# Layer 0 as one program by quarters, block-diagonal values in layer 2, a scatter that adds into the output

## What was changed

- Layer 0 is one phase. `x` and the transposed context arrive by quarters, the bias of the output projection is added by a product of TensorE, and the residual, the second norm, the gate and the third norm run by quarters, interleaved. The lower halves of the weights are all made on GpSimd. The shared expert uses two banks for each of its products where it used three.
- Layer 2's attention: the values lie block-diagonally, 34 columns for a head and two sequences, prepared on GpSimd during layer 1's FFN together with the clears and loads of the keys; the running maxima are kept in rows as an upper and a lower half and broadcast by two rounded (fp32r) products; the normalised value is centred ahead of the division.
- Clears of GpSimd stand behind the norm in layer 1's and layer 3's attention. In layer 1's FFN the last conversion of the context for layer 3 goes from GpSimd to ScalarE, and the scales of the quantization take fewer steps.
- Layer 3's FFN: the shared result is stored to the output first, and the routed rows are scattered with an addition in DRAM.

```diff
 # layer 0
-def layer0_attention(k):
-def layer0_ffn(k):
+def layer0(k):
...
-            nc.vector.tensor_tensor(k.lo["down0"][:, :], col["down0"], k.hi["down0"][:, :], ALU.subtract)
+            for name in SPLIT[0:4]:
+                lower(name)
+            biased(0)
+            biased(1)
+            norm_rate(k, pool, ln1, 0)
+            biased(2)
+            norm_rate(k, pool, ln1, 1)
+            biased(3)
+            norm_rate(k, pool, ln2, 0)
+            norm_rate(k, pool, ln1, 2)
...
+            def residual(q):
+                dve.wait_ge(o_bank, q + 1)
+                for j, t in enumerate(tiles(q)):
+                    i = V.scalar_tensor_tensor(res[:, t, :], ps[4 + q][:, j * P:(j + 1) * P], k.poison[:, t:t + 1],
+                                               k.h[:, t, :], ALU.add, ALU.add)
+                i.then_inc(res_done, 1)
+                dve.wait_ge(res_done, q + 1)
+                norm_stats(k, dve, ln1, q, res)
...
+            residual(0)
+            residual(1)
+            merged(0)
+            residual(2)
+            merged(1)
+            residual(3)
+            merged(2)
+            merged(3)
...
+            attend(0)
+            for q in range(1, NQ):
+                attend(q)
+                project(q - 1)
+            project(NQ - 1)
...
-    gates, ups, accs = ps[0:3], ps[3:6], ps[6:8]
+    turn_bank, lg_bank, accs = ps[4], ps[5], ps[6:8]
+    gates, ups = (ps[0], ps[1], ps[4]), (ps[2], ps[3], ps[5])
 # layer 1 attention (layer 3 attention alike)
-            nc.gpsimd.memset(qs[:, :, :], 0.0).then_inc(qs_zero, 1)
+            norm_gpsimd(k, pool, 0)
+            for j in range(2):
+                for q in range(NQ):
+                    i = nc.gpsimd.memset(qs[:, j, q * W:(q + 1) * W], 0.0)
+            i.then_inc(qs_zero, 1)
             nc.gpsimd.memset(vblk[:, :, :, :, :], 0.0).then_inc(qs_zero, 1)
-            norm_gpsimd(k, pool, 3)
 # layer 1 FFN
-            G.tensor_scalar(k.ctx_int3, wide, ROUND, None, ALU.subtract).then_inc(k.ints3, 1)
+            cleared(range(9))
+            pool.wait_ge(k.v_zero, 1)
+            filled(range(9))
...
 # layer 2 attention
-        for b in range(2):
-            r = slice(S * b, S * (b + 1))
-            for h in range(H2):
-                m = nc.tensor.matmul(ps[4 + t % 2][r, h * HV:(h + 1) * HV], k.act_buf[r, t % 2, h * S:(h + 1) * S], v1[r, t, h, :], start=True, stop=True)
+        for h in range(H2):
+            m = nc.tensor.matmul(ps[4 + t % 2][0:S, 2 * h * HV:2 * (h + 1) * HV], k.act_buf[:, t % 2, h * S:(h + 1) * S],
+                                 k.v1[t][:, 2 * h * HV:2 * (h + 1) * HV], start=True, stop=True)
...
-            norm_gpsimd(k, pool, 5)
-            G.memset(ks[:, :, :], 0.0).then_inc(ks_zero, 1)
-            G.memset(v1[:, :, :, HD2:HV], 1.0)
-            G.tensor_copy(v1[:, :, :, 0:HD2], k.ctx[:, :, :].rearrange("p t (h d) -> p t h d", h=H2)).then_inc(v_done, 1)
+            norm_gpsimd(k, pool, 2)
...
-                nc.tensor.matmul(ps[t % 2][:, :], col["same2"], ms[:, t % 2, :, :].rearrange("p h s -> p (h s)"), start=True, stop=False)
+                for i, m in enumerate((max_hi, max_lo)):
+                    nc.tensor.matmul(ps[t % 2][:, :], sel[:, j * P:(j + 1) * P], m[:, g, :, :].rearrange("p h s -> p (h s)"), start=i == 0, stop=False)
 # layer 3 FFN
+            for q in range(NQ):
+                a, b = q * TQ, (q + 1) * TQ
+                sp.wait_ge(s.x, q + 1)
+                sp.dma_start(k.out[0:NTOK, :].rearrange("(t p) d -> p t d", p=P)[:, a:b, :], k.x[:, a:b, :]).then_inc(k.stored, 16)
             sp.wait_ge(returned, 16 * R3)
...
+            pool.wait_ge(k.stored, 16 * NQ)
             for r in range(R3):
                 pool.wait_ge(y_done, r + 1)
-                nc.gpsimd.indirect_dma_start(k.expert_y, bass.IndirectOffsetOnAxis(y_row[:, r:r + 1], 0), rows[:, r, 0:D], None).then_inc(returned, 16)
+                nc.gpsimd.indirect_dma_start(k.out, bass.IndirectOffsetOnAxis(y_row[:, r:r + 1], 0), rows[:, r, 0:D], None, compute_op=ALU.add).then_inc(returned, 16)
...
-                V.scalar_tensor_tensor(k.x[:, a:b, :], back[:, a:b, :], k.tg[:, 7:8], k.x[:, a:b, :], ALU.mult, ALU.add).then_inc(k.x_final, 1)
```

More of the change, by code:

```diff
@@ L181, in setup_after_layer0 @@
     for pack in LATE_PACKS:
+        if pack == "p3":
+            with ExitStack() as rounded:
+                k.sel2, k.max_hi, k.max_lo = (rounded.enter_context(k.nc.sbuf_tensor(n, [P, NT2 * P], mybir.dt.float32r)) for n in ("sel2", "max_hi", "max_lo"))
         add_pack(k, ctx, pack)
@@ L457, in expert_chunks, with norm_sems @@
-def expert_chunks(kind, chunks, gate, up, down):
-    return [(kind,) + tuple(w[:, c * P:(c + 1) * P] for w in (gate, up, down)) for c in range(chunks)]
-def experts_sems(k, tag):
-    s = Names()
-    s.g_bank = k.sem(tag + "_gate")
-    s.u_bank = k.sem(tag + "_up")
-    s.sg = k.sem(tag + "_silu")
-    s.t = k.sem(tag + "_prod")
-    s.down = k.sem(tag + "_down")
-    s.yT = k.sem(tag + "_yT")
-    s.y = k.sem(tag + "_y")
-    s.x = k.sem(tag + "_x")
-    return s
+def norm_sems(k, tag):
+    s = Names()
+    s.stats, s.mv, s.steps, s.rate, s.out = (k.sem(f"ln{tag}_{n}") for n in ("stats", "mv", "steps", "rate", "out"))
+    return s
@@ new lines, in norm_stats, with norm_rate @@
+def norm_stats(k, dve, s, q, src):
+    for t in tiles(q):
+        i = k.nc.vector.bn_stats(out=k.stats[:, t, :], in_=src[:, t, :])
+    i.then_inc(s.stats, 1)
+    dve.wait_ge(s.stats, q + 1)
+    for t in tiles(q):
+        i = k.nc.vector.bn_aggr(out=k.mv[:, t, :], in_=k.stats[:, t, :])
+    i.then_inc(s.mv, 1)
+def norm_rate(k, pool, s, q):
+    G, ALU = k.nc.gpsimd, k.ALU
+    a, b = q * TQ, (q + 1) * TQ
+    pool.wait_ge(s.mv, q + 1)
+    G.tensor_scalar(k.shift[:, a:b], k.mv[:, a:b, 0], -1.0, None, ALU.mult)
+    G.tensor_scalar(k.rstd[:, a:b], k.mv[:, a:b, 1], LN_EPS, None, ALU.add).then_inc(s.steps, 1)
+    pool.wait_ge(s.steps, 2 * q + 1)
+    G.tensor_tensor(k.rstd[:, a:b], k.rstd[:, a:b], k.minus_half[:, a:b], ALU.pow).then_inc(s.steps, 1)
+    pool.wait_ge(s.steps, 2 * q + 2)
+    G.tensor_tensor(k.shift[:, a:b], k.shift[:, a:b], k.rstd[:, a:b], ALU.mult).then_inc(s.rate, 1)
@@ L476, in split_matmul, with norm_apply @@
+def norm_apply(k, act, s, q, src, dst):
+    act.wait_ge(s.rate, q + 1)
+    for t in tiles(q):
+        i = k.nc.scalar.activation(dst[:, t, :], src[:, t, :], k.ACT.Identity, bias=k.shift[:, t:t + 1], scale=k.rstd[:, t:t + 1])
+    i.then_inc(s.out, 1)
 def split_matmul(k, out, weights, moving, start, stop):
@@ new lines, in _, with turned @@
+            for name in SPLIT[0:4]:
+                upper(name)
+            for q in range(NQ):
+                act.wait_ge(h0_bank, q + 1)
+                nc.scalar.copy(k.hT[:, columns(q)], ps[q][:, :]).then_inc(h0_done, 1)
+            for q in range(NQ):
+                act.wait_ge(aT_bank, q + 1)
+                nc.scalar.copy(aT[:, columns(q)], ps[q][:, :]).then_inc(aT_done, 1)
+                if q == 1:
+                    upper("down0")
+            def turned(q):
+                act.wait_ge(h2_bank, q + 1)
+                nc.scalar.copy(k.hT[:, columns(q)], turn_bank[:, :])
+                nc.scalar.copy(hT_hi[:, columns(q)], turn_bank[:, :]).then_inc(x_hi, 1)
@@ new lines, in _, with keys_values @@
+            dve.wait_ge(k.loaded["p0"], 16)
+            V.tensor_copy(k.identb[:, :], col["ident"])
+            def keys_values(j):
+                dve.wait_ge(kv_bank, j + 1)
+                V.tensor_tensor(kv[:, 2 * j:2 * j + 2, :], ps[j][:, :].rearrange("p (t n) -> p t n", t=2),
+                                col["bkv0"][:, None, :].broadcast_to([P, 2, 2 * D]), ALU.add).then_inc(kv_done, 1)
+            for q in range(NQ):
+                dve.wait_ge(x_in[q], 16)
+                norm_stats(k, dve, ln0, q, k.x)
+                if q >= 1:
+                    keys_values(2 * q - 2)
+                    keys_values(2 * q - 1)
@@ new lines, in _ @@
+            keys_values(6)
+            keys_values(7)
+            for j in range(B // 4):
+                dve.wait_ge(ktv_bank, j + 1)
+                V.tensor_tensor(ktv[:, 4 * j:4 * j + 4, :], ps[j][:, :].rearrange("p (b n) -> p b n", b=4),
+                                col["head8"][:, None, :].broadcast_to([P, 4, D]), ALU.mult).then_inc(ktv_done, 1)
+            dve.wait_ge(k.mask_loaded, 16)
+            V.tensor_reduce(k.poison[:, :], k.mask[:, :, :], axis=k.X, op=ALU.max).then_inc(poison, 1)
@@ L740, in _ @@
         def _(pe):
-            pe.wait_ge(k.loaded["p1"], 16)
+            pe.wait_ge(k.loaded["p0"], 16)
+            for t in range(NT):
+                if t % TQ == 0:
+                    pe.wait_ge(ctxT_in[t // TQ], 16)
+                i = nc.tensor.matmul(ps[t // 2][:, (t % 2) * 2 * D:(t % 2 + 1) * 2 * D], k.ctxT[:, t * P:(t + 1) * P],
+                                     col["wkv0"], start=True, stop=True)
+                if t % 2:
```

(101 more changed lines are left out.)

639 lines of the change are left out of this document (312 added, 327 removed).

## The program it belongs to

```python
for l in range(4):
    x = x + tanh(g_xattn[l]) * attention_l(layernorm(x), ctx)
    x = x + tanh(g_ffn[l]) * ffn_l(layernorm(x))

# layer 0 attention: no softmax; residual and a second norm inside
o = concat_heads((Q @ K.T / dk) @ V) @ wo + bo
return layernorm(layernorm(x) + o) * ln_g + ln_b
# layer 0 FFN: 16 experts of width 176, the best 4 weighted, and a shared expert
scores = sigmoid(x @ gate_w.T)             # groups, then the best 4
y = einsum('tei,ehi,te->th', silu(x @ gate) * (x @ up), down, combine_w)
y = y + silu(x @ sgate) * (x @ sup) @ sdown

# layer 2 attention: 8 heads of 16, per sequence of 64
F = cumsum(log_sigmoid(fg))
log_D = where(lower_triangle, F[s] - F[t] + ig[t], -inf)
m = max(log_D, -1)
C = (q @ k.T / 4) * exp(log_D - m)
n = maximum(abs(sum(C, -1)), exp(-m)) + 1e-6
h = (C / n) @ v
return (h - mean(h)) / sqrt(var(h) + 1e-5) * norm_w

# layer 3 FFN: 8 experts, the best one alone, and a shared expert
return score_of_best_expert_path(x) + silu(x @ sg) * (x @ su) @ sd
```

## The kernel as it stood

| | us |
|---|---|
| median of 3 runs | 850.26 (848.38 to 851.46) |
| the profiled execution | 853.55, its span 851.7 |

### Profiler output for the unedited kernel

The page is one execution under the profiler, slowest core; times in us unless marked ns, Lnnn a source line. Parts: engine busy times, 40 slices in busy tenths (PEclk is TensorE's granted clock), DMA queues, the critical chain, the costliest instruction groups (busy, mean ns, idle before and its releaser), DMA issues. The chain is left out here.

```text
span 851.7 us, 11055 instructions
## 1 busy us (share of the span) xinstructions
PE 643.4 (76%) x3596; PEld 481.3 (57%) x3600; DVE 550.8 (65%) x1441; ACT 363.8 (43%) x646; POOL 312.1 (37%) x298
## 2 busy tenths in 40 slices
PE   4914978999999967899974897699914536279793
PEld 3813746888888846677761455567712325254682
DVE  3885725666666655679858777437889967653353
ACT  2615334555555534265522553623437643142230
POOL 2954004666666652000747001455220040107252
PEclk9865898999999997599975998589956756659897
DMA  9000016345444519300000000300000000001313
GB/s 357 15 0 2 1 30 153 128 127 129 132 124 128 128 50 269 146 1 2 1 1 0 1 2 0 50 1 2 1 2 0 1 0 2 2 0 48 87 38 121
DMA packets 31129, 48.56 MB, mean 57 GB/s; under 512 B 7856, under 2 KB 16176, under 8 KB 29920
## 3 DMA queue, kind: packets, MB, share of 16 engines
q1 hardware_dynamic: 29824, 45.28, 18.7%
q0 software_dynamic: 1248, 2.57, 0.9%
HBM read 42.57 MB, written 5.26 MB: 56 GB/s over the span
## 5 line engine op out<-in xcount | busy, mean ns | idle before, releaser
L576 POOL TENSOR_TENSOR act_lo<-w_dn,act_hi 128x512 fp32r<-128x512 f32 x88 | 113.9, 1295 | 112.2 <-ACT act_hi L606 112.2
L706 DVE TENSOR_TENSOR work<-bank,w_ga 128x512 f32<-128x512 f32 x88 | 60.8, 691 | 77.4 <-PE bank L551 62.5
L606 ACT CAST act_hi<-w_dn 128x512 fp32r<-128x512 f32 x88 | 54.7, 621 | 90.6 <-DVE w_dn L713 90.6
L255 ACT ACTIVATE h<-x,shift,rstd 128x128 f32<-128x128 f32 x96 | 39.3, 484 | 78.0 <-POOL shift L246 78.0
L241 POOL TENSOR_SCALAR shift<-mv 128x8 f32<-128x8 f32 x18 | 5.3, 292 | 155.8 <-DVE mv L224 154.9
L713 DVE TENSOR_TENSOR w_dn<-bank,work 128x512 f32<-128x512 f32 x88 | 59.7, 680 | 0.0
L611 ACT ACTIVATE bank<-bank 128x512 f32<-128x512 f32 x88 | 51.0, 580 | 3.1 <-PE bank L551 3.1
L275 PE MATMUL bank<-w_p,h 128*128 128x128 f32 x80 | 18.8, 386 | 43.2 <-ACT h L255 41.5
L1405 PE MATMUL bank<-w_p,arena 128*128 128x512 f32 x96 | 47.5, 648 | 1.7 <-ACT arena L1331 1.7
L944 PEld LDWEIGHTS bank<-arena,work 128*128 128x128 f32 x256 | 32.5, 198 | 20.8 <-ACT work L921 20.2
L549 PE MATMUL bank<-hT_hi,hi_gate 128*128 128x512 f32 x88 | 36.4, 413 | 8.7 <-DVE w_dn L713 8.7
(11 more groups left out here) (420 smaller groups left out, 1741.8 us busy)
## 6 DMA issues: line engine op xcount, KB each, us to landing
w_ga<-combine SPq DMA_DIRECT2D x32, 256.0 KB, 3.4
w_ga<-combine SPq DMA_DIRECT2D x16, 224.0 KB, 3.1
w_ga<-combine SPq DMA_DIRECT2D x16, 192.0 KB, 2.9
w_ga<-combine SPq DMA_DIRECT2D x16, 160.0 KB, 2.8
w_ga<-combine SPq DMA_DIRECT2D x16, 128.0 KB, 3.0
w_ga<-combine SPq DMA_DIRECT2D x16, 96.0 KB, 2.7
w_p<-p_dram SPq DMA_DIRECT2D x1, 1536.0 KB, 8.2
sorted_x<-zero SPq DMA_DIRECT2D x1, 1483.5 KB, 22.7
```

The costliest lines, as they stand in the source:

```text
L255: i = k.nc.scalar.activation(dst[:, t, :], src[:, t, :], k.ACT.Identity, bias=k.shift[:, t:t + 1], scale=k.rstd[:, t:t + 1])
L576: nc.gpsimd.tensor_tensor(act_lo[:, i % 3, :], act3[:, i % 3, :], act_hi[:, i % 3, :], ALU.subtract).then_inc(lo_done, 1)
L606: nc.scalar.copy(act_hi[:, i % 3, :], act3[:, i % 3, :]).then_inc(hi_done, 1)
L706: V.tensor_tensor(prod[:, i % 4, :], ups[(SHARED + i) % 3][:, :], wb[:, i % NB, :], ALU.mult).then_inc(prod_done, 1)
```

## On the chip

The edit saved 5.2% of the run time.

The changed kernel takes 806.23 us (median, 804.9 to 807.55), and the kernel before takes 850.49 us on the same chip: a ratio of 0.948, with a 95% interval of 0.946 to 0.951. The profiled execution took 807.55 us, with a span of 805.6 us and a granted clock of 0.841. The profiled execution of before took 853.55 us, with a span of 851.7 us and a clock of 0.834. The spans differ by 46.1 us and the medians by 44.3 us, so about 2 us of what follows from the two traces belongs to the executions and not to the kernels (in layer 0 it is more, as the experiments show).

What follows compares the result with a forecast made beforehand. Chains between engines were taken to bound layer 0, and TensorE layer 2's tiles. Savings of 13 + 15 + 2 + 2 + 3 + 2 + 9 = 46 us gave a forecast of 806 us, range 793 to 823.

Steps and rivals of the forecast that it cites:

- Layer 0, 13 us forecast: Layer 0: residual near 40 us, both norms by quarters until about 72 us, the end of the routing moving with it; 13 us.
- so the residual begins only at 51.43 us: Layer 0 before: VectorE holds one small multiplication for 12.07 us while GpSimd streams, which delays the residual.
- The loop of layer 2, 15 us forecast: Layer 2's attention: TensorE sets 3.9 us a tile; fewer weighing pieces and rounded broadcasts save 1.0 us for 16 tiles, 15 us.
- Ahead of the loop of layer 2, 2 us forecast: Ahead of layer 2's loop: the clear moved away frees a 3.82 us step, worth 2 us.
- Layer 1's attention, 2 us forecast: Layer 1's attention: GpSimd's clears placed behind the norm give 2 us.
- The conversion in layer 1's FFN, 3 us forecast: Layer 1's FFN: the long conversion leaves GpSimd, where smaller steps replace it; 3 us.
- Shorter norms and scales, 2 us forecast for the whole kernel: Norms and scales: shorter chains of steps give 2 us.
- The end, 9 us forecast: Kernel's end: reading back, adding and storing fill the last 10.3 us and go; with accumulation landing later, 9 us remain.
- accumulating into the output may land 1.5 us later: Kernel's end: scattering with addition into the output may land 1.5 us later, taken off the saving there.
- They go: Kernel's end: reading back, adding and storing, which fill the last 10.3 us, disappear.
- The strongest way to slower: Layer 3's end: scatters wait for the stored shared part until 836 us; about 866 us if quarters gain nothing; slower 0.02.

## Afterwards

### Why the prediction of 806 us came true though several of its terms missed

The main causes of 850.49 to 806.23 us are two. Layer 2's attention loop lost 1.08 us on TensorE in each of 16 tiles, and layer 0 by quarters brought its experts forward, by 14.2 us in the traces. With the weighing alone put back to 32 small products a tile the changed kernel took 816.9 us, with the exact broadcast of the maxima put back 811.41 us, so these two are worth 10.7 and 5.2 us. With layer 0 alone put back as two phases it took 819.4 us (on another chip; by the ratios to the kernel before about 14 us). Together that is some 30 of 44 us; the rest was read from traces and not isolated by a run. Each term of the prediction in turn:

**Layer 0, 13 us forecast: the size was right, a step of the reason was not.** Predicted was a residual from about 40 us and experts from about 72 us; the trace has 37.61 us and 72.37 us. The stage to layer 1's norm became 16.25 us shorter in the traces, and putting the old layer 0 back cost 11.1 us in a trace and about 14 us by the ratios. The step that failed is "so the residual begins only at 51.43 us", with a 12.07 us hold of VectorE as the reason. That was one execution, which took 853.55 us against a median of 850.49. In a run with the same two phases, and all the rest as changed, VectorE's small multiplication took 0.31 us, the subtraction behind it was held instead (9.10 us, where it takes 3.26 us with the mask first), and the residual began at 46.89 us. With the hold of the small step removed from the kernel before, by loading the mask ahead of the tokens, the time went only from 849.86 to 847.39 us, within what the runs can tell, and with the early mask but the old phases the otherwise changed kernel took 818.0 us. So the new order is worth some 12 us without that hold. Where they come from was not tested piece by piece, but two traces say more than the prediction did: 6.0 us are there long before the residual. With the old phases and the early mask TensorE's products of keys with values wait until 21.90 us for VectorE, which first waits for all of the tokens and does the whole first norm; by quarters they begin at 15.94 us. The two norms behind the residual, on which the prediction built, bring 2.4 us of the 8.2 us by which the shared experts come earlier. A quarter's rate step on GpSimd takes 1.9 us and not the 2.7 us of the forecast, which is that of half the tokens.

VectorE and GpSimd hold each other here by turns. In the two traces in which VectorE's subtraction ran at once (3.26 and 3.68 us), four additions on GpSimd took 7.81 us instead of 4.99. The Trainium skill, page "SBUF — State Buffer", section "Who interferes with whom", says that the two engines share a pair of ports, that a copy, cast or scalar operation of VectorE may take it for the whole instruction, and that a two-input VectorE operation from SBUF contends with GpSimd's reads. The traces agree that it is such steps that stretch: a 128x16 scalar step took 12.07, 1.25, 0.31 and 0.17 us in four of the traces, and a two-input subtraction 9.10 and 3.26 us. The step of 12.07 us was held for longer than one instruction of GpSimd: meanwhile GpSimd ended its work at 37.5, 43.6 and 48.5 us, and the step ended at 48.52 us.

**The loop of layer 2, 15 us forecast: the mechanism was right, the size too small.** The prediction priced the two savings on TensorE at 0.87 and 0.45 us a tile and cut their sum of 1.32 to 1.0 us because VectorE was thought to come close as a limit. Both steps were off and nearly cancel. A tile went from 3.89 to 2.81 us, and TensorE set both: undone alone, the weighing cost 0.71 us and the broadcasts 0.37 us, which together are the whole 1.08 us, so VectorE took nothing away. (Sixteen tiles at 1.0 us are also 16 us and not 15.) The loop went from 66.80 to 48.07 us, 18.7 us less, and one part of that was in no term. The timeline of before, TensorE and then VectorE:

```profile
583.06 1.12 PE L1688 MATMUL bank<-arena,w_p 128*128 128x512 f32 x2
588.11 1.12 PE L1688 MATMUL bank<-arena,w_p 128*128 128x512 f32 x2
...
577.86 0.81 DVE L1612 SCALAR_TENSOR_TENSOR arena<-arena 128x32 f32<-128x32 f32 x1
...
583.97 0.68 DVE L1642 TENSOR_TENSOR work<-bank,arena 128x512 f32<-128x512 f32 x1
```

This tile takes 5.05 us and so does one at 599.80 us, 2.3 us more than the pace for both. VectorE is why: eight steps on the division and centring of finished tiles stand in one piece ahead of the next tile's own, from 577.86 to 583.97 us. It is no accident of one execution, as a second trace with the old loop has the same two tiles of 5.05 us. In the changed kernel, which centres ahead of the division, every tile from the fourth on takes 2.81 us or less. No run put that part back alone.

In this loop sixteen products over both samples cost less than 32 over one, although each adds twice the rows, with half of them zeros.

The Trainium skill, page "TensorE: Matmul & The Clock Gate", section "LDWEIGHTS (loading the stationary operand)", says that the time to load the stationary operand goes by its columns and not by its rows. The traces agree nearly: 16 loads of 128x64 took 1.01 us and 32 loads of 64x64 1.73 us, 0.063 and 0.054 us each, so twice the rows cost little more.

**Ahead of the loop of layer 2, 2 us forecast, 1.1 measured.** The moved clear did free VectorE, but the stretch from the norm to the first broadcast went only from 26.88 to 25.82 us. The step on VectorE was not all that held it.

**Layer 1's attention, 2 us forecast: this missed.** The stage took 131.73 us before and 132.02 us after. The norm's rate did begin earlier, by 1.9 us within the stage, when the clears were put behind it. But the transposes of the norm's output stand behind TensorE's context products. The timeline of after, TensorE:

```profile
302.62 7.10 PE L1246 MATMUL bank<-w_p,ctxT 128*128 128x72 f32 x32 [4.59 <-DMA w_p<-p_dram]
309.51 1.91 PE L281 MATMUL bank<-w_p,h 128*128 128x128 f32 x8
```

TensorE is busy until 309.5 us with products that need only the loaded weights, and the transposes begin 9.54 us after the stage does; before it was 9.43 us. The step of the prediction that failed is that the clears on GpSimd hold this stage: theirs is a wait that ends before TensorE's own work does.

**The conversion in layer 1's FFN, 3 us forecast, 4.8 measured, with part of another term in it.** The timeline of after, VectorE in that stage:

```profile
442.06 0.34 DVE L1344 TENSOR_SCALAR small<-small 128x4 f32<-128x4 f32 x1
442.44 0.18 DVE L1345 RECIPROCAL small<-small 128x4 f32<-128x4 f32 x1
442.65 2.01 DVE L1542 TENSOR_SCALAR h<-h,small 128x128 f32<-128x128 f32 x4
...
446.85 2.19 DVE L1344 TENSOR_SCALAR small<-small 128x4 f32<-128x4 f32 x1
```

The longest held step of VectorE there was 6.08 us before (at 461.17 us) and is 2.19 us now, and the scale takes two small steps where it took four. The second group of transposes begins 19.02 us into the stage instead of 20.84 us. VectorE's first search for the largest value of the hidden rows begins 24.33 us into it instead of 27.98 us, and the eight of these take 40.1 us from first to last instead of 41.3 us. How the 4.8 us divide between the hold and the shorter scale was not run.

**Shorter norms and scales, 2 us forecast for the whole kernel: too small.** Layer 2's FFN alone, with its shorter scale, became 2.59 us shorter. No run isolates it.

**The end, 9 us forecast: this missed, and most of all.** The read back, add and store of before are gone as predicted, but the last stage became only 1.9 us shorter. From VectorE's last rows to the end the kernel needed 13.8 us before and 9.9 us now, 3.9 us less instead of 9. Two steps failed here. The first is "accumulating into the output may land 1.5 us later", as the only price of the addition. No row had given that figure, but the landing was sized well enough: 3.3 us from issue to landing (median of the 23) where the last one took 2.22 us before. The price is in the issue: an indirect scatter of 128 rows takes GpSimd 1.56 us with addition and 0.96 us without, 1.86 against 1.26 us with the gap. The 23 of them fill GpSimd without a pause from 758.76 to 801.4 us, slower than the rows come (one piece in 1.72 us), so the last issue begins 4.1 us after the last rows instead of 1.2, 2.9 us more. With the same scatter without addition (routed rows left out of the output) the kernel took 801.75 us, 4.5 us less, and its last issue again began 1.2 us after the rows. The same queue's packets went from 1248 to 3824 for the same 2.57 MB. The second is "They go", said of all of the last 10.3 us: some 2.5 us still pass between the landing of the last scatter, by its median of 3.3 us, and the end of the span. They aren't the addition's, as without it 5.0 us pass from the beginning of the last issue to the end. What fills them no row shows.

A further 2 us went in front of it: from the stage's start to VectorE's last rows it is 99.45 us before and 101.45 us now. The first routed product comes after the same 53.5 us in both, the first rows 1.45 us later than before, and the pieces then follow in 1.72 instead of 1.70 us. This is no matter of one execution: the six traces of kernels that store the shared part first need 101.45 to 101.75 us, the two of kernels that don't 99.45 and 99.68 us.

TensorE waits 3.8 us for its sorted rows in both kernels, and its granted clock falls to the lower level (1.2 GHz) behind that wait in both. Before, it was back at the full 2.4 GHz in the window of 798 to 802 us, 6 us after the first routed product at 791.92 us; now in that of 758 to 762 us, some 10 us after 747.74 us. In the four microseconds ahead of each return the clock was 0.54 and 0.52. That more of the stage ran at half clock is shown, but it isn't the whole cause: in the trace of the scatter without addition the clock was back after 3 us and fell again behind another wait (0.87, then 0.57 in the windows of 750 to 754 and 754 to 758 us), and its rows came no earlier (101.74 us). There VectorE had to wait for the sorted rows until 5.2 us after the first product, 4.5 us in the changed kernel and 4.2 us before. The stores of the shared part, which now begin at 746.75 us beside the fetch of sorted rows and took 4.9 us to land instead of 2.6, are the likely reason for both, and no run took them away.

The sum came out because the misses cancelled, and that is luck. (46 us less than 850.26 us is 804.3 us and not 806, so the forecast was set 2 us above its own sum; the medians differ by 44.3 us, the two traces by 46.1 us.) By the stages of the traces, about 11 us more than forecast came from layer 0 (3.3), from layer 2's loop and the work behind it (3.7 and 1.6) and from the two FFNs (1.8 and 0.6); about 11 us less came from the end (7.1), the clears in layer 1 (2.3), the stretch ahead of layer 2's loop (0.9) and layer 3's attention (0.6). The strongest way to slower, that the scatters would have to wait for the stored shared part until 836 us, did not happen: the first scatter waits for VectorE's rows, at 758.76 us, and not for the stores.

### What to carry to other kernels

Price a new instruction by its issue on its engine, times its count, against the pace of what feeds it; not only by when its data land. When a step takes forty times its usual length in one profile, look for a neighbour that holds it, and in a second profile for whether the hold falls on the same step: take the saving from the stage's other limits and not from that step. Splitting a stage into quarters can gain most at its start, where the first quarter no longer waits for the whole input. Where TensorE sets a loop of small products, fewer and wider ones can pay even when half of their operand is zeros, as they did here.

### What the runs showed of the hardware

- An indirect scatter of 128 rows with addition into DRAM takes GpSimd 1.56 us to issue, and the same without addition 0.96 us; the packets of its queue went from 1248 to 3824 for the same 2.57 MB.
- Two rounded float32 broadcasts of 128x512 hold TensorE for 0.58 us until the next product begins, one exact float32 broadcast for 0.96 us.
- The hold between GpSimd and VectorE fell on a 128x16 step in one execution (12.07 us) and on the 128x2816 subtraction behind it in another (9.10 us), with the same instructions in the same order.
- GpSimd can be the one that is held: four 128x512 additions took 7.81 us beside VectorE's subtraction and 4.99 us where that subtraction came later.
- In the last stage the granted clock came back 6 us after the first product behind a wait of TensorE in one kernel, and 10 us after it in the other, with the same products and nearly the same wait (3.87 and 3.83 us). In a third, with a wait of 3.69 us, it came back after 3 us and fell again.
